# Decayed neighbour sums: the support as two float32r parts held stationary, weights by Exp, two streams of rows

## The diff under test

The support is kept as two float32r parts, side by side in 128 columns, and is the stationary operand; a group's 512 weights (float32r, 4 bytes each) are the moving one, so a unit has one product matmul, whose result has features by rows. The encode is Exp with a bias by kind of block, and the carry reads the weight's bits as int32, with min and mult. Two streams of 1024 rows run interleaved, the second 14 steps behind the first, so that four chains of count, encode and carry alternate instead of two; stream 0 takes supers 0 and 2, stream 1 supers 1 and 3. At the end of a super ScalarE copies the bank, TensorE turns it back and adds the parts with a matmul against two stacked identities, and VectorE adds x and the bias. x is loaded once in row order and normalised there (power of -0.5 on GpSimd, scaled before the transpose). There are five adjacency buffers instead of four, and other lags.

```diff
-    BUFS = 4
-    FINE = 4
-    LAGS = (5, 12)
+    BUFS = 5
+    DELAY = 14
+    LAGS = (5, 2)
...
+    UNITS = [(k, st, k - st * DELAY, g) for k in range(STEPS + DELAY) for g in range(2) for st in range(2)
+             if 0 <= k - st * DELAY < STEPS]
...
-        wts = [sb(f"wts{g}", [P, SLOTS[g], GR], BF16) for g in range(GROUPS)]
-        sp = sb("sp", [P, ALL, W3], BF16)
+        wts = [[sb(f"wts{st}{g}", [P, SLOTS[st], GR], FR) for g in range(2)] for st in range(2)]
+        sp = sb("sp", [P, ALL, 2 * D], FR)
...
-                act.activation(wts[g][:, m % SLOTS[g]].bitcast(I16), cnt_ps[:, g], ACT.Relu
-                               ).then_inc(wts_ready, 1)
+                act.activation(wts[st][g][:, j % SLOTS[st]], cnt_ps[:, i % 2], ACT.Exp,
+                               bias=offset[:, kind:kind + 1], scale=LN2).then_inc(wts_ready, 1)
...
+            def high(e):
...
+                act.activation(sp[:, b:b + LB, 0:D], sup_ps(LB), ACT.Copy, scale=no_carry[:, 0:1]
+                               ).then_inc(high_ready, 1)
...
+            def copy_out(st, g, s):
+                act.wait_ge(product_done[st][g], s + 1)
+                act.copy(scratch[:, g], acc_ps[:, 2 * st + g]).then_inc(acc_copied[st][g], 1)
...
-                dve.tensor_scalar(unit_rows(dst, g), wts[g][0:1, m % SLOTS[g]].bitcast(I16),
-                                  float(FULL), None, ALU.min).then_inc(carry_ready, 1)
+                dve.tensor_scalar(dst, wts[st][g][0:1, j % SLOTS[st]].bitcast(I32), CAP, 2.0 ** -23, ALU.min, ALU.mult
+                                  ).then_inc(carry_ready, 1)
...
+            def low(e):
...
+                dve.scalar_tensor_tensor(sp[:, b:b + LB, D:2 * D], sup_ps(LB), no_carry[:, 0:1], sp[:, b:b + LB, 0:D],
+                                         ALU.mult, ALU.subtract).then_inc(parts_ready, 1)
...
+            def add_rows(st, g, s):
...
+                dve.tensor_tensor(tiles_of(q, g), acc_ps[:, 2 * st + g, 0:GT * D], tiles_of(q, g), ALU.add
+                                  ).then_inc(rows_summed[st][g], 1)
...
+            for i, (k, st, j, g) in enumerate(UNITS):
+                for nxt in following(i):
+                    mask(nxt)
...
+                upto = i if DELAY <= k < STEPS else i + 1
+                for c in range(carried, upto):
+                    carry(c)
+                carried = max(carried, upto)
...
-                for i in tiles:
-                    end = pe.matmul(acc_ps[:, g * 2 + i // 2, (i % 2) * W3:(i % 2 + 1) * W3],
-                                    wts[g][:, m % SLOTS[g], i * P:(i + 1) * P], sp[:, BLOCKS - n],
-                                    start=n == 0 and i % 2 == 0, stop=True, skip_group_check=True)
+                end = pe.matmul(acc_ps[:, 2 * st + g], sp[:, BLOCKS - n], wts[st][g][:, j % SLOTS[st]],
+                                start=n == 0, stop=True, skip_group_check=True)
...
+            def turn(st, g, s):
...
+                for t in range(GT):
+                    end = pe.matmul(acc_ps[:, 2 * st + g, t * D:(t + 1) * D], scratch[:, g, t * P:(t + 1) * P], pair[:],
+                                    start=True, stop=True)
...
             for i, (k, st, j, g) in enumerate(UNITS):
...
+                count(i)
+                for nxt in following(i):
+                    transpose(nxt)
+                products(st, j, g)
```

## The program it belongs to

```python
# x (4096, 64), adj (4096, 4096) of 0.0 and 1.0, weight (64, 64), bias (64,), all float32
h = jnp.maximum(_layernorm(x, axis=-1), 0.0)        # eps 1e-5
support = h @ weight
mask = (adj != 0).astype(support.dtype)
rank = jnp.cumsum(mask, axis=1)
deg = rank[:, -1:]
k = jnp.minimum(deg, 100.0)
pos = rank - (deg - k)
w = mask * jnp.where(pos > 0, 0.5 ** (k - pos), 0.0)
return x + (w @ support + bias)
```

## Baseline

| | |
|---|---|
| median of the timed runs | 240.65 us |
| the profiled execution: its time; span | 240.34 us; 238.6 us |
| busy share: PE, PEld, DVE, ACT, POOL | 92%, 75%, 84%, 69%, 22% |
| granted TensorE clock | 0.993 |
| GB/s by slice of 1/40 of the span, slices 7 to 13 | 396 385 394 387 388 386 387 |
| 30 to 60 us: PE busy, DVE busy, ACT busy, GB/s | 28.08, 26.29, 20.91, 387 |
| 120 to 180 us: PE busy, DVE busy, ACT busy, GB/s | 59.20, 52.67, 45.57 (77 instructions), 322 |
| end of the last encode; end of the span | 230.38 us; 238.6 us |
| DVE tensor_tensor, 128x512 f32 (centring), mean | 681 ns |

### Its profile

One profiled execution on the slowest core, in us unless ns is written; L12 is line 12 of the kernel. 1 busy time (PEld: TensorE's weight loads), 2 busy tenths in 40 slices (PEclk: granted clock), 3 DMA queues, 4 the chain that ended last, 5 costly groups with the idle time before them and its releaser, 6 DMA issues.

```text
span 238.6 us, 6030 instructions
## 1 busy us (share of the span) xinstructions
PE 220.7 (92%) x2435; PEld 179.3 (75%) x2435; DVE 200.3 (84%) x576; ACT 164.4 (69%) x279; POOL 51.6 (22%) x132
## 2 busy tenths in 40 slices
PE   5667688999999999999999999999999999999995
PEld 1535565787878787888888787888888787888884
DVE  2499978999998989898888888898889888898852
ACT  2367466677777777777777677777777676777750
POOL 6038807888894000100000000000000000000000
PEclk9799999999999999999999999999999999999999
DMA  6999999999999998899969999899969888900001
GB/s 179 265 285 345 348 372 396 385 394 387 388 386 387 371 348 311 278 399 349 344 237 345 337 343 347 283 397 345 347 236 343 320 306 309 378 35 3 0 3 44
DMA packets 45431, 70.82 MB, mean 297 GB/s; under 512 B 8348, under 2 KB 40604, under 8 KB 45404
## 3 DMA queue, kind: packets, MB, share of 16 engines
q1 hardware_dynamic: 43957, 69.36, 83.3%
q0 software_dynamic: 240, 0.79, 0.8%
q10 hardware_dynamic: 1207, 0.29, 0.6%
HBM read 69.39 MB, written 1.05 MB: 295 GB/s over the span
## 4 chain that ended last, share of the span: by engine, by line
PE 83%; DVE 11%; issue 3%; DMA 1%; ACT 0%; ACTq 0%
PE acc_ps L590 35%; PE cnt_ps L581 24%; PE tr_ps L564 23%; DVE mask_t L381 3%; DVE mask_t L391 3%; PE acc_ps L545 1%; DMA xs<-in_x 1%; DVE sums L459 1%; DVE stat L414 1%; DVE stat L405 1%; DVE xc L149 1%; PE acc_ps L533 0%; ACT wts L330 0%; ACTq L319 0%; DVE stat L407 0%
## 5 line engine op out<-in xcount | busy, mean ns | idle before, releaser
L330 ACT ACTIVATE wts<-cnt_ps 128x512 int16<-128x512 f32 x264 | 157.9, 598 | 59.0 <-PE cnt_ps L581 58.6
L381 DVE TENSOR_SCALAR mask_t<-tr_ps 128x512 bf16<-128x512 bf16 x256 | 107.9, 422 | 25.4 <-PE tr_ps L564 11.9
L590 PE MATMUL acc_ps<-sp,wts 128*128 128x192 bf16 x1056 | 126.7, 246 | 0.0
L581 PE MATMUL cnt_ps<-mask_t,cnt_w 128*128 128x512 bf16 x248 | 94.4, 381 | 9.9 <-DVE mask_t L391 9.5
L564 PEld LDWEIGHTS tr_ps<-ident_h,adj_sb 128*128 128x128 bf16 x1056 | 81.1, 98 | 29.5 <-DVE mask_t L381 0.8
L564 PE MATMUL tr_ps<-ident_h,adj_sb 128*128 128x128 bf16 x1056 | 102.2, 220 | 0.3 <-DVE mask_t L381 0.3
L590 PEld LDWEIGHTS acc_ps<-sp,wts 128*128 128x128 bf16 x1056 | 84.6, 98 | 2.0
L391 DVE TENSOR_SCALAR mask_t<-wts 1x512 bf16<-1x512 int16 x248 | 75.2, 303 | 0.5
L581 PEld LDWEIGHTS cnt_ps<-mask_t,cnt_w 128*128 128x128 bf16 x248 | 24.2, 97 | 16.4 <-DVE mask_t L391 15.0
L310 POOL DMA_DIRECT2D out_x<-out_sb x3 | 1.8, 613 | 126.2 <-DVE out_sb L476 126.2
L459 DVE TENSOR_REDUCE sums<-acc_ps 128x128 f32<-128x384 f32 x16 | 8.7, 545 | 3.8 <-PE acc_ps L590 3.8
(11 more groups left out here) (52 smaller groups left out, 49.5 us busy)
## 6 DMA issues: line engine op xcount, KB each, us to landing
adj_sb<-in_adj SPq DMA_DIRECT2D x24, 2036.0 KB, 9.2
adj_sb<-in_adj SPq DMA_DIRECT2D x4, 2160.0 KB, 10.1
adj_sb<-in_adj SPq DMA_DIRECT2D x3, 1020.0 KB, 9.4
adj_sb<-in_adj SPq DMA_DIRECT2D x3, 1016.0 KB, 11.2
adj_sb<-in_adj SPq DMA_DIRECT2D x3, 508.0 KB, 6.4
xb<-in_x SPq DMA_DIRECT2D x1, 1024.0 KB, 8.3
out_x<-out_sb POOLq DMA_DIRECT2D x3, 256.0 KB, 7.1
xs<-in_x SPq DMA_DIRECT2D x3, 224.0 KB, 6.6
```

Source lines behind the costliest of these rows:

```text
L330: act.activation(wts[g][:, m % SLOTS[g]].bitcast(I16), cnt_ps[:, g], ACT.Relu).then_inc(wts_ready, 1)
L381: dve.tensor_scalar(unit_rows(dst[0:rows], g), tr_ps[g][0:rows, 0:GR], 0.0, None, ALU.not_equal).then_inc(mask_ready, 1)
L581: pe.matmul(cnt_ps[:, g], weights[:], unit_rows(counts, g), start=True, stop=True).then_inc(counted, 1)
L590: end = pe.matmul(acc_ps[:, g * 2 + i // 2, (i % 2) * W3:(i % 2 + 1) * W3], wts[g][:, m % SLOTS[g], i * P:(i + 1) * P], sp[:, BLOCKS - n], ...
```

## A guess before measuring

It took TensorE's unit as 0.67 us, with VectorE the rival limit at about 0.70, and assumed 0.71. Terms of 30, 10, 148, 22 and 5 gave 215 us, 217 unprofiled; it predicted 216, range 203 to 238.

## On the chip

Run time went up by 3.1%.

The changed kernel takes 248.46 us (median of 4 runs, 247.29 to 252.84) against 240.53 us before: ratio 1.031, 95% interval 1.026 to 1.036. It is slower, by about 8 us. The forecast was 216 us.

What follows compares the result with a forecast made beforehand.

Steps and rivals of the forecast that it cites:

- the first 30 us: Start of the kernel: keeps its length, 30 us with 17 encodes, since arrivals and the normalisation fill it.
- the prediction's 17: Number of encodes the prediction placed in the first 30 us of the kernel.
- the term of eleven units at 0.9: After the first 30 us: 11 more units of stream 0 alone at 0.9 us each, 10 us.
- The float32r product: TensorE's steady stretch: one 512-column product streams at the bf16 rate, falling from 0.33 to about 0.22 us.
- The mis-sized term: TensorE's steady unit: perhaps 0.05 us added where the 4-byte weights load less well hidden.
- The middle: While both streams run: 208 units at 0.71 us, 148 us.
- The end: Stream 1 alone: 28 units at about 0.78 us, 22 us; then copy, turn, addition and store, 5 instead of 8.
- VectorE's carry was feared at 0.68 us: Rival on VectorE: carry at one element a cycle, about 0.94 us a unit, time near 268 us.

## Looking back

### Why the prediction was wrong

It said 216 us, faster; measured were 248.46 us against 240.53 before. (Its sum gave 217.)

**The main cause: the normalisation holds up a stream that runs alone.** The prediction let the first 30 us keep their length and gave the next eleven units of the lone first stream 0.9 us each, so that 28 units would be done at 40 us. The first 30 us did keep their length: 15 encodes ended in them, and 14 in the kernel before (the prediction's 17 is a misreading of that trace). But the 28th came at 53 us, and one unit took 1.7 us between 20 and 60 us. With the normalisation and support of the three later sets of rows left out, the 28th encode came at 39 us and the kernel took 230.1 us, 18.0 less. The same work left out of the kernel before saved 1.0 us (239.4 against 240.4). The step that failed is the term of eleven units at 0.9: it put nothing for the normalisation behind the first 30 us, as if that work were over by then or hidden. In the kernel before it hides behind the adjacency's arrival (without it TensorE waits 4.6 us in one piece for data), and its last support matmuls start at 35 us. In the changed kernel the support matmuls of the three later sets start at 32, 44 and 54 us. Meanwhile the transfers ran ahead, filled five buffers and fell to 27 GB/s between 50 and 60 us, while two chains waited behind pieces of this work in the queues. VectorE's three pieces in one unit, for example (0.73, 0.66 and 0.66 us in a row at 20 us), stood ahead of a carry, and TensorE idled 1.9 us for it. Each set's support matmuls, with K and N of 64, took 2.0 us in 16 instructions at the full clock; before it was 1.05 in 8.

**The float32r product bought almost nothing.** The prediction took it from 0.33 to 0.22 us, plus perhaps 0.05 for a load less well hidden. It did stream at about the rate of a bf16 one where its weights were loaded early: behind another product, with its load 0.23 us ahead of it, the next matmul came 0.23 us later. But in the steady stretch it follows the transposes; its own load, 0.19 us against 0.10 for bf16, starts 0.02 us ahead of it, and the next matmul came 0.32 us later. That was so whether a count or a second product came next, so the load of the next one is not the cause; the product's own load is the likely one, though a cost of the change from bf16 to float32r was not tested apart from it. With the same 512 columns read as bf16 (load 0.10 us) the next matmul came after 0.23, the unit fell from 0.75 to 0.67 us, and the kernel took 230.8 us, 17.3 less. The mis-sized term is the one put down to this load: 0.10 us a unit instead of 0.05. Against the kernel before, whose products took 0.33 too, it costs nothing; it is why the steady stretch won only 7 us, too few for the 12 lost ahead of it. The Trainium skill, "TensorE: Matmul & The Clock Gate", section "Architectural detail: the array is 16× 32×32, not 1× 128×128", says that TensorE's queue can pull weight loads ahead of matmuls that are running. The trace agrees for a count's load behind a bf16 product (0.11 us ahead) and a second product's load behind a float32r one (0.23 ahead); a count's load behind a float32r product started only with its count.

**The steady pace and the end.** The middle was forecast at 0.71 a unit, 148 us for 208. Its first eight units still fell into the slow stretch, and the other 200 took 0.757 on average, 0.745 where nothing interrupted them. The end was forecast at 22 us for 28 units of the lone second stream and 5 behind them; it took 27 and 5. There TensorE was given two products in a unit for ten units, the first stream's late ones beside its own (0.98 us a unit), and after that the lone chain ran at 0.85 and not 0.78; the encode in it took 0.69 us, where the prediction had 0.60. Early stretch, middle and end missed by about 13, 13 and 5 us; the sum was 215 us of span, the measured span 246.2.

**What held.** VectorE's carry was feared at 0.68 us, which would have given 268 us. It took 0.41, and mask and carry in turn fit into 0.67 us, so VectorE was no limit at 0.745. The Trainium skill, "VectorE: DVE Perf Modes", section "The perf-mode tier table (the rule you actually need)", lists tensor_scalar on float32 in SBUF at 2×. The trace fits, though the carry reads int32, which that table doesn't name: its 512 elements took 0.41 us, where centring, a two-operand instruction on 512 float32 elements, took 0.68.

**What stays open.** TensorE's clock was at half rate (1.2 GHz) in parts of the early stretch, 0.66 to 0.84 on the mean of ten microseconds, some 17 us in all between 20 and 60. An attempt to hold it up with added matmuls raised the mean from 0.79 to 0.87 and the time to 256.7 us, with no more units passing in the stretches at full clock. Three executions of the changed kernel differ in the clock by themselves: at a mean of 0.949, 0.962 and 0.972 the span was 247.0, 246.2 and 245.3 us, so some 11 us less at half rate went with 1.7 us less. At that price the 17 us are worth about 2.5 us, an estimate from these three. By it the clock is a small part of the early loss; its share of the 18.0 us was not isolated by an experiment, nor were the shares of the engines.

### What to carry to other kernels

Setup work that costs nothing is often hidden behind arrivals. A change that brings the data sooner, or lets fewer chains run beside that work, exposes it: look for the stretch where the transfers stop because the buffers are full, and count units per stretch, not busy shares. When a matmul changes type, read the distance to the start of the next instruction behind it and how early its own weight load starts, not its stream time alone, and test a wait that the profile names by removing its cause.

### What the runs showed of the hardware

- A 128x128 float32r weight load took 0.19 us, a bf16 one 0.10. From a 512-column float32r product behind bf16 transposes, with its load starting 0.02 us ahead, 0.32 us passed to the next matmul; with its load 0.23 us ahead, behind another float32r product, 0.23. From a bf16 product behind the same transposes it was 0.23.
- VectorE started an instruction that was ready 0.33 us after a mask or carry that shows 0.40 to 0.42.
- ScalarE wrote the Relu of a 64x512 tile, neighbouring elements 32 bytes apart, in 1.10 us; a Relu of 128x512 in row order took 0.59 in the kernel before.
- GpSimd took 1.70 us for the power of 128x8 elements, where a multiplication of as many took 0.20 to 0.25.
